# The output projection as three products of exact f16 halves

**Profiler page.** The page is one execution under the profiler, slowest core; times in us unless marked ns, Lnnn a source line. Parts: engine busy times, 40 slices in busy tenths (PEclk is TensorE's granted clock), DMA queues, the critical chain, the costliest instruction groups (busy, mean ns, idle before and its releaser), DMA issues.

```text
span 630.2 us, 32811 instructions; the slowest of 8 cores (617.1 to 630.2 us)
## 1 busy us (share of the span) xinstructions
PE 551.1 (87%) x14450; PEld 395.7 (63%) x14450; DVE 509.2 (81%) x1247; ACT 320.8 (51%) x922; POOL 285.0 (45%) x411
## 2 busy tenths in 40 slices
PE   1998998788787988999899988999899989889995
PEld 0783677566656765577656874587558765655531
DVE  1399789998998699997999899779989799965552
ACT  2858538444655376435843583337643673324421
POOL 4016021719862446536472457244662754264241
PEclk9998999799997999999999998999999999959997
DMA  6800100200011001100110000110100010011001
GB/s 166 272 4 1 34 4 5 70 5 3 5 35 37 3 4 37 36 21 20 38 37 20 21 13 28 36 36 5 38 3 20 22 36 4 21 53 38 20 34 50
DMA packets 10323, 21.04 MB, mean 33 GB/s; under 512 B 963, under 2 KB 963, under 8 KB 10182
## 3 DMA queue, kind: packets, MB, share of 16 engines
q1 hardware_dynamic: 10182, 18.95, 9.4%
HBM read 14.75 MB, written 4.19 MB: 30 GB/s over the span
## 4 chain that ended last, share of the span: by engine, by line
PE 68%; issue 12%; DVE 11%; ACT 5%; POOL 2%; DMA 1%; SPq 0%; POOLq 0%; ACTq 0%; DVEq 0%
PE bank L657 9%; PE bank L544 7%; PE chain_ps L611 7%; PE bank L545 6%; PE bank L677 6%; PE bank L546 6%; PE bank L601 5%; PE o_ps L611 5%; PE bank L535 4%; PE state_ps L611 3%; DVE acc L1125 3%; DVE inv L1216 3%; DVE outer L1212 2%; PE chain_ps L621 2%; ACT acc L812 1%
## 5 line engine op out<-in xcount | busy, mean ns | idle before, releaser
L1125 DVE SCALAR_TENSOR_TENSOR acc<-bank,taps,acc 128x253 f32<-128x253 f32 (+2 forms) x252 | 104.1, 471 | 0.0
L1216 DVE TENSOR_TENSOR inv<-inv,outer 128x30 f32<-128x30 f32 (+14 forms) x240 | 87.1, 363 | 8.0
L1212 DVE TENSOR_TENSOR outer<-inv 128x30 f32<-128x30 f32 (+14 forms) x240 | 87.3, 364 | 6.8
L847 ACT ACTIVATE u_sb<-chain_ps 128x128 f32<-128x128 f32 x64 | 17.9, 280 | 110.0 <-PE chain_ps L611 109.9
L657 PE MATMUL bank<-w_o,o_gated 128*128 128x512 f32 x128 | 68.8, 655 | 1.3 <-issue 1.3
L677 PE MATMUL bank<-w_f,late_rows 128*128 128x512 f32 x128 | 65.9, 641 | 0.0
L1567 POOL TENSOR_TENSOR o_rstd<-o_var,minus_half 128x16 f32<-128x16 f32 x16 | 46.5, 2918 | 22.9 <-DVE o_var L1238 22.9
L1553 POOL TENSOR_TENSOR neg_b_gram<-neg_b_gram,mask_rows 128x256 f32<-128x256 f32 x32 | 22.7, 728 | 61.7 <-DVE neg_b_gram L1173 61.7
L924 ACT ACTIVATE grid_q<-z_q,inv_scale 128x32 fp8e4<-128x32 f32 x224 | 48.9, 315 | 0.0
L1539 POOL TENSOR_TENSOR kv_tok<-v_tok,k_norm 128x1024 f32<-128x1024 f32 x8 | 15.3, 1911 | 71.9 <-issue 71.9
L601 PE MATMUL bank<-kq 32*32 32x64 f32 x2048 | 37.5, 215 | 11.2 <-issue 11.1
(11 more groups left out here) (248 smaller groups left out, 1523.9 us busy)
## 6 DMA issues: line engine op xcount, KB each, us to landing
x_in<-in_x_dram SPq DMA_DIRECT2D x8, 512.0 KB, 3.8
late_rows<-in_x_dram SPq DMA_DIRECT2D x7, 512.0 KB, 3.8
out_dram<-late_rows SPq DMA_DIRECT2D x12, 256.0 KB, 2.1
late_rows<-in_L_attn_Wk_dram SPq DMA_DIRECT2D x4, 256.0 KB, 6.4
late_rows<-in_L_attn_Wq_dram SPq DMA_DIRECT2D x4, 256.0 KB, 8.1
late_rows<-in_L_attn_Wv_dram SPq DMA_DIRECT2D x4, 256.0 KB, 9.5
late_rows<-in_L_attn_Wg_dram SPq DMA_DIRECT2D x4, 256.0 KB, 9.6
z_q<-in_L_ffn_weight_dram SPq DMA_DIRECT2D x2, 512.0 KB, 7.5
```

The costliest lines, as they stand in the source:

```text
L1125: dve.scalar_tensor_tensor(a[:, m, lag:], b[:, m, 0:G - lag], taps_of(g)[:, t, 2 * half + m, j:j + 1], a[:, m, lag:], ALU.mult, ALU.add).t ...
L1212: dve.tensor_tensor(o, inv[:, j + 1:, j:j + 1].broadcast_to([P, n, j]), inv[:, j:j + 1, 0:j].broadcast_to([P, n, j]), ALU.mult).then_inc(s ...
L1216: dve.tensor_tensor(inv[:, j + 1:, 0:j], inv[:, j + 1:, 0:j], o, ALU.add).then_inc(s.sem, 1)
```

**Timings so far.**

| what | value |
|---|---|
| measured time, median of 3 runs | 631.34 us (630.37 to 632.57) |
| profiled execution: time of all cores | 632.15 us |
| span of the slowest core (core 6) | 630.2 us |
| mean granted TensorE clock, core 6 | 0.963 of full speed |
| TensorE matmuls (PE) busy | 551.1 us, 87% |
| VectorE (DVE) busy | 509.2 us, 81% |
| ScalarE (ACT) busy | 320.8 us, 51% |
| GpSimd (POOL) busy | 285.0 us, 45% |
| chain that ended last | PE 68%, issue 12%, DVE 11%, ACT 5%, POOL 2%, DMA 1% |
| largest line of that chain | PE bank L657, the output projection, 9% |

**Computes.**

```python
def reference(x, Wq, Wk, Wv, Wo, Wg, Wb, cq_w, cq_b, ck_w, ck_b, cv_w, cv_b, nw, weight, bias):
    h = layernorm(x)
    q = l2norm(silu(causal_conv1d(h @ Wq, cq_w, cq_b))) / sqrt(32)   # 16 heads of 32
    k = l2norm(silu(causal_conv1d(h @ Wk, ck_w, ck_b)))
    v = silu(causal_conv1d(h @ Wv, cv_w, cv_b))
    gate, beta = h @ Wg, sigmoid(h @ Wb)
    def step(S, q_t, k_t, v_t, b_t):            # delta rule, one token after another
        S = S + outer(k_t, (v_t - k_t @ S) * b_t)
        return S, q_t @ S
    o = scan(step)
    o = o * rsqrt(mean(o * o, head) + 1e-5) * nw * silu(gate)
    x = x + layernorm(o @ Wo)                   # the output projection
    xd, wd = mx_quantize(layernorm(x)), mx_quantize(weight)   # FP6 grid, blocks of 32
    return x + layernorm(xd @ wd.T + bias)
```

**Patch.**

`project_out` makes each f32 product out of three f16 ones: high by high, high by low, low by high. The gated heads are still multiplied out in f32; then ScalarE copies them to f16 (`high_o`), and GpSimd, or VectorE behind the bodies, subtracts that copy from them (`low_o`). Powers of two keep the halves in range: `o_rstd` gets one factor more on GpSimd, the row scale of y another. Wo is loaded ahead of Wf, its maximum is found with those of the other weights, and in body 0 ScalarE sums it, GpSimd centres and scales it and ScalarE makes its high half; GpSimd makes its low half in body 1. f32 Wo lies in the space of the second buffers of `gate` and `o_tok`.

```diff
@@ -32,6 +32,7 @@
 PARTS = 3
 GRID_UP = 2.0 ** 6
 W_UP = 2.0 ** -14
+O_UP = 2.0 ** -11
 TIE_DOWN = -2.0 ** -27
 HEADS = D // C
 CONV_B = 3 * Q4 * TAPS
@@ -78,11 +79,12 @@
 
         w_hi = {n: sb(f"w_{n}_hi", [Q4, D], F16) for n in "kqvg"}
         w_lo = {n: sb(f"w_{n}_lo", [Q4, D], F16) for n in "kqvg"}
-        w_o = sb("w_o", [Q4, D])
         w_f = sb("w_f", [Q4, D])
+        w_hi["o"] = sb("w_o_hi", [Q4, D], F16)
+        w_lo["o"] = sb("w_o_lo", [Q4, D], F16)
         w_hi["b"] = sb("w_b_hi", [Q4, P], F16)
         w_lo["b"] = sb("w_b_lo", [Q4, P], F16)
-        split_order = "kqbvg"
+        split_order = "kqbvgo"
         power = sb("power", [len(split_order)])
         inv_power = sb("inv_power", [len(split_order)])
         half_power_b = sb("half_power_b", [1])
...
@@ -142,14 +144,20 @@
         state = [sb(f"state{p}", [Q4, C]) for p in range(2)]
         rhs = sb("rhs", [Q4, C])
         u_sb = sb("u_sb", [Q4, C])
-        gate = [sb(f"gate{p}", [Q4, G]) for p in range(2)]
-        o_tok = [sb(f"o_tok{p}", [NC, Q4, C]) for p in range(2)]
+        late_pair = sb("late_pair", [2, Q4 * G])
+        gate = [sb("gate0", [Q4, G]), late_pair[:, 0].rearrange("p (q t) -> p q t", q=Q4)]
+        o_tok = [sb("o_tok0", [NC, Q4, C]), late_pair[:, 1].rearrange("p (c q v) -> p c q v", c=NC, q=Q4)]
...
 
         o_mean = sb("o_mean", [NC, Q4])
         o_var = sb("o_var", [NC, Q4])
         o_rstd = sb("o_rstd", [NC, Q4])
         o_scaled = v_tok[:].rearrange("p q c v -> p (q c v)").rearrange("p (c q v) -> p c q v", c=NC, q=Q4)
-        o_gated = sb("o_gated", [Q4, G])
+        o_hi = sb("o_hi", [Q4, G], F16)
+        o_lo = sb("o_lo", [Q4, G], F16)
+        o_up = sb("o_up", [1])
+        nw_up = sb("nw_up", [1])
+        y_down = sb("y_down", [1])
         late_rows = sb("late_rows", [8, NT * D])
         o_ch, unused_y, x_10, x_11, unused_f, x_d, _, f_sb = (late_rows[:, n].rearrange("p (s n) -> p s n", s=NT) for n in range(8))
         x_1 = [x_10, x_11]
...
@@ -397,9 +415,13 @@
             part = slice(P * n, P * n + P)
             eng.wait_ge(o_turned.sem, o_turned.after(g, n + 1))
             eng.wait_ge(gate_made.sem, gate_made.after(g, 2))
+            eng.tensor_tensor(o_gated[:, :, part], o_gated[:, :, part], gate[parity(g)][:, :, part], ALU.mult).then_inc(gated.sem, 1)
+
+        def low_o(eng, g, n):
+            part = slice(P * n, P * n + P)
+            eng.wait_ge(o_high_made.sem, o_high_made.after(g, n + 1))
             eng.wait_ge(y_full.sem, y_full.after(back(g, 1), n + 1))
-            eng.tensor_tensor(o_gated[:, :, part], o_ch.rearrange("p q c t -> p q (c t)")[:, :, part], gate[parity(g)][:, :, part],
-                               ALU.mult).then_inc(gated.sem, 1)
+            eng.tensor_tensor(o_lo[:, :, part], o_gated[:, :, part], o_hi[:, :, part], ALU.subtract).then_inc(o_split.sem, 1)
 
         def rows_times(eng, dst, src, scale):
 
...
@@ -452,8 +474,8 @@
             load_weight("q", Wq)
             load_weight("v", Wv)
             load_weight("g", Wg)
+            sp.dma_start(w_o, Wo.rearrange("(c p) n -> p c n", p=P)).then_inc(wo_loaded, 16)
             sp.dma_start(z_q[:], Wf[0:G].rearrange("(s p) n -> p s n", p=P)).then_inc(wf_loaded, 16)
-            sp.dma_start(w_o[:], Wo.rearrange("(c p) n -> p c n", p=P)).then_inc(wo_loaded, 16)
             sp.dma_start(bias_row[0:PARTS], bias.rearrange("(o n) -> o n", o=1).broadcast_to([PARTS, D])).then_inc(bias_loaded, 16)
 
             def load_next(i):
...
@@ -651,10 +673,13 @@
                 b = bank[bank_no[name]]
                 if kcs[0] == 0:
                     open_bank(name, body)
-                    pe.wait_ge(gated.sem, gated.after(g, n + 1))
-                    pe.wait_ge(wo_scaled, Q4)
+                    pe.wait_ge(o_split.sem, o_split.after(g, n + 1))
+                    pe.wait_ge(wo_low_made, Q4)
                 for kc in kcs:
-                    last = pe.matmul(b[:], o_gated[:, kc, P * n:P * n + P], w_o[:, kc], start=(kc == 0), stop=(kc == Q4 - 1))
+                    hi, lo = o_hi[:, kc, P * n:P * n + P], o_lo[:, kc, P * n:P * n + P]
+                    pe.matmul(b[:], hi, w_hi["o"][:, kc], start=(kc == 0), stop=False)
+                    pe.matmul(b[:], hi, w_lo["o"][:, kc], start=False, stop=False)
+                    last = pe.matmul(b[:], lo, w_hi["o"][:, kc], start=False, stop=(kc == Q4 - 1))
                 if kcs[-1] == Q4 - 1:
                     last.then_inc(y_full.sem, 1)
 
...
@@ -744,6 +769,12 @@
                 n = split_order.index(name)
                 if name == "b":
                     act.wait_ge(wb_placed, 1)
+                elif name == "o":
+                    act.wait_ge(wo_loaded, 16)
+                    act.wait_ge(params_loaded, 16)
+                    act.activation(w_lo[name][:].rearrange("p c n -> p (c n)"), w_stage[name], ACT.Abs, scale=nw_col,
+                                   accum_out=w_max[:, n:n + 1]).then_inc(max_made, 1)
+                    return
                 else:
                     for kc in range(Q4):
                         act.wait_ge(loaded[name][kc], 16)
...
@@ -834,6 +865,8 @@
             def gate_silu(g, half):
                 act.wait_ge(gated.sem, gated.after(back(g, 2), NT))
                 act.wait_ge(gate_full.sem, gate_full.after(g, half + 1))
+                if g == 1:
+                    act.wait_ge(wo_low_made, Q4)
                 act.activation(gate[parity(g)][:, 2 * half:2 * half + 2],
                                bank[bank_no[f"g{half}"]][:].rearrange("p (m t) -> p m t", m=2), ACT.Silu,
                                scale=power[:, 4:5] if g else 1.0).then_inc(gate_made.sem, 1)
...
@@ -867,9 +900,9 @@
 
             def square_row(name, g, n, full, unused):
 
-                act.wait_ge(row_scaled[name].sem, row_scaled[name].after(back(g, 1), 2 * n + 1))
+                act.wait_ge(row_scaled[name].sem, row_scaled[name].after(back(g, 1), scale_steps[name] * n + 1))
                 act.wait_ge(full.sem, full.after(g, n + 1))
-                act.activation(unused[:, n], bank[bank_no[f"{name}{n}"]][:], ACT.Square, accum_out=row_sum[name][:, n:n + 1])\
+                act.activation(unused[:, n], bank[bank_no[f"{name}{n}"]][:], ACT.Square, scale=y_down[:] if name == "y" else 1.0, accum_out=row_sum[name][:, n:n + 1])\
                    .then_inc(row_summed[name].sem, 1)
 
             def square_y(g, n):
@@ -878,13 +911,24 @@
             def square_f(g, n):
                 square_row("f", g, n, f_full, unused_f)
 
-            def sum_outputs():
-
-                act.wait_ge(lo_made, pieces_to("k"))
+            def sum_wo():
                 act.wait_ge(wo_loaded, 16)
                 for kc in range(Q4):
-                    act.wait_ge(wo_summed, kc)
-                    act.activation(unused_y[:, 0], w_o[:, kc], ACT.Copy, accum_out=wo_sum[:, kc:kc + 1]).then_inc(wo_summed, 1)
+                    act.activation(w_hi["o"][:, kc], w_o[:, kc], ACT.Copy, accum_out=wo_sum[:, kc:kc + 1]).then_inc(wo_summed, 1)
+
+            def high_wo():
+                act.wait_ge(wo_scaled, Q4)
+                act.wait_ge(wo_summed, Q4)
+                act.activation(w_hi["o"][:].rearrange("p c n -> p (c n)"), w_stage["o"], ACT.Copy).then_inc(wo_high_made, 1)
+
+            def high_o(g, n):
+                part = slice(P * n, P * n + P)
+                act.wait_ge(gated.sem, gated.after(g, n + 1))
+                act.wait_ge(y_full.sem, y_full.after(back(g, 1), n + 1))
+                act.activation(o_hi[:, :, part], o_gated[:, :, part], ACT.Copy).then_inc(o_high_made.sem, 1)
+
+            def sum_bias():
+                act.wait_ge(lo_made, pieces_to("k"))
                 act.wait_ge(bias_loaded, 16)
                 act.activation(unused_y[0:PARTS, 1], bias_row[0:PARTS], ACT.Copy, accum_out=bias_sum[0:PARTS]).then_inc(bias_summed, 1)
 
...
@@ -995,8 +1039,15 @@
                         if (end or weight_half) and 3 * c + n == 14:
                             move_d(g3, 0)
                             move_d(g3, 1)
+                        if tail and 3 * c + n == 8:
+                            for h in range(NT):
+                                high_o(g2, h)
+                        if (i, 3 * c + n) == (0, 7):
+                            sum_wo()
+                        if (i, 3 * c + n) == (0, 20):
+                            high_wo()
                         if (i, 3 * c + n) == (1, 20):
-                            sum_outputs()
+                            sum_bias()
                         if (i, 3 * c + n) == (2, 20):
                             sum_wf()
                         if (i, 3 * c + n) == (3, 3):
@@ -1014,8 +1065,14 @@
                 if n == 0:
                     for h in range(NT):
                         square_o(last - 1, h)
+                if n == 4:
+                    high_o(last - 1, 0)
                 if n in (5, 6):
                     norm_x1(last - 2, n - 5)
```

(82 more changed lines are left out.)

**Estimate beforehand.** TensorE was taken to bound the bodies, with VectorE close behind. 631.3 - 9 (bodies) - 1 (behind them) + 0.5 (group 0) = 621.8 us; predicted 621.5 us, range 614 to 629, chance 0.88 of faster by over 0.3%.

**Outcome.** The kernel now needs 1.0% more time.

The changed kernel takes 638.1 us (median of ten runs), 1.0101 times the kernel before [1.0068, 1.0134] (632.3 us beside it, ten runs). Ratios and intervals in this document leave out executions in which the cores of a die ran at a lower clock and took longer. It is 1% slower; the forecast was 621.5 us.

A forecast was written before the change was run, and what follows sets the result against it.

The forecast's parts named there:

- The price of the products: Output projection on TensorE: three f16 products take 0.66 us where one f32 product takes 0.91, saving 0.25 each.
- 9 of 12: Bodies 2 to 7: of 12 us TensorE saving, 9 arrive, as VectorE has some 6 us slack and engines hand over.
- The step that failed: Bodies: per half, a ScalarE copy (0.6 us), a GpSimd subtraction (1.3) and small steps fall to engines with 30 us free.
- The way I named as the strongest to the other side: Six bodies: TensorE waits 1.5 us each for GpSimd's low half, longer tail and start make 633 us; 0.07 slower by over 0.3%.
- a gain of 1 us: Behind the bodies: 4 us less TensorE; last half +1.3 copy and subtraction, +0.3 row scale, -1.0 shorter products; 1 us gained.
- Group 0 and body 1: Group 0: about 8 us more of ScalarE and 4 us of GpSimd, mostly in gaps, cost +0.5 us.

**Why the prediction was wrong.**

**The price of the products was right.** I counted 0.66 us for three f16 products in place of 0.91 for an f32 one; the trace after shows 0.65. With such products alone, from other operands and with nothing split, the kernel took 622.0 us, 0.980 of the kernel before, and the six bodies with an output projection took 391.6 us instead of 401.1: 9.5 us, where I had expected 9 of 12 because VectorE has little slack.

**The step that failed: that the added copies, subtractions and small steps fall to engines with 30 us free per 70, and so were priced at nothing in the bodies.** I had kept 9 us for the bodies; the change kept 1.9 (399.2 us), a miss of 7.1. The 3 us that I held back for VectorE's slack and the hand-overs are what the bare products lose already, 2.5 of 12, so that nothing was left for the added work. Free time on ScalarE and GpSimd was no measure, since VectorE, with about 64 of 70 us busy, waits for both.
- Without copies and subtractions in the bodies they took 395.2 us, 4.0 less than the change. A part of that is seen directly: two ScalarE copies (1.14 us) ahead of the squares of the queries hold VectorE 1.2 us in body 7, and without them that body is 1.3 us shorter.
- Even with every copy and subtraction of the heads left out, and the low half of Wo too, the bodies took 394.7 us, 3.1 above the bare products. What is left beside the products is Wo's earlier making and the factor steps on GpSimd. The traces show two delays of VectorE that stay: its sums of six columns take 0.35 to 0.8 us more a body, one of them 0.87 us instead of 0.16 in body 5, where one more 0.35 us step (the factor on o_rstd) puts GpSimd's multiplication beside it; and its wait for the row scale of y, which got a step more, is 1.28 us instead of 0.78 in each of bodies 2 to 6. That these two make up the 3.1 us was not run, and part of the second body ran at a lower clock in that profile.

**The way I named as the strongest to the other side came true in its outcome and not in its mechanism.** I had said that the gain is used up if TensorE waits 1.5 us in each body for the low half from GpSimd, VectorE's rhythm holds the rest, and start and tail grow. TensorE did wait (0.8 to 1.9 us in five of the six bodies). But with that wait taken away the bodies took 398.4 us, 0.8 less, which is within the spread of kernels with the same bodies: when TensorE stopped waiting, VectorE set the rhythm.

**Behind the bodies, a gain of 1 us was forecast and 6.1 us were lost: a miss as large as that in the bodies.** I counted the copy and the subtraction (+1.3), the row scale (+0.3) and the shorter products (-1.0) for the last half alone.
- The wait was sized right and the products were not. On core 0 TensorE waited 2.69 us before the last twelve products instead of 1.37, its clock fell to the lower of its two levels, and the twelve took 4.16 us, where they take 2.59 at the higher one and eight f32 records had taken 3.51: +0.65 us instead of -1.0. The same happened on seven of eight cores.
- The last eight records of the linear layer took 5.4 us or more on all cores. Before, they took 3.7 on five cores and about 6.5 on three, so that this part of the loss fell only on cores that had not had it already: on the slowest core before, the tail grew by 3.0 us and not 6.1.
- I had left out what lies ahead of the last half. The median time from the last turn of the inverse to the start of the last projection grew by 3.6 us, of which the longer wait is 1.35.
- Without copy and subtraction behind the bodies the stretch was 79.2 us, against 83.5 in the change and 77.4 before; with copy and subtraction, but TensorE kept busy with idle products through the waits, it was 80.2 and the kernel 634.7 us. The two overlap and can't be added. Putting f32 products back there, without copy and subtraction, did not help (83.9 us): on four of eight cores they came at the lower clock, behind a wait of 2.1 us whose cause stays open.

**Group 0 and body 1 were counted at +0.5 us and cost 3.** Body 1 is 2.6 us longer. Without GpSimd's four subtractions for the low half of Wo it was 1.5 us shorter: they run beside two of VectorE's sums of two SBUF operands, which take 1 us each instead of 0.15. I had counted engine time in gaps, not what it does to the neighbour. The other 1.1 us was not run.

**Main cause.** What is added around the products delays VectorE, and TensorE behind the bodies, by more than the cheaper products give. The products give -9.5 us in the bodies. Against that stand +7.6 us there (4.0 go with the copies and subtractions, about 3 stay without them), +2.6 in body 1 (1.5 of it the subtractions for the low half of Wo), +6.1 in the tail (4.3 of it copy and subtraction) and +0.5 at the start. So 9.8 of these 16.8 us went away in runs that left a piece of the split out, stage by stage. With all of it left out at once the kernel went from 1.010 of before to 0.997, some 8 us by these ratios.

**What stays open.** With every copy and subtraction left out the kernel is at 0.997 of before [0.9936, 1.0005], the bare products at 0.980. Bodies (3.1 us) and tail (0.8 us) explain 4 of the 11 us between them. The rest lies in the start and body 1, which ran at a low clock in that profile and in which the making of Wo in group 0 wasn't taken out by itself. These two kernels ran on different chips, and on the second the kernel before took 638.8 us and has no profile, so the clock's part in this rest isn't known.

**What to carry to other kernels.**

Where two engines are both about 90% busy, cheaper work on one gives its saving only if nothing is added that the other waits for; ask what each added operation stands in front of, not whether its engine has time. Short VectorE operations with two SBUF operands took nearly as long here as the GpSimd operation beside them (0.95 and 1.08 us beside 1.13), so a small step on GpSimd can move a large one onto them. In the latency-bound end of a kernel, steps ahead of a product can also cost the clock at which it runs; filling the waits with idle products won back 3.3 us here. And where the slowest core sets the time, look at it and not only at the median of the cores.

**What the hardware showed that I had not expected.**

- TensorE's clock at the end goes with the wait before the last projection, but not strictly. Behind waits of 1.30 to 1.70 us the projection ran at the higher level on all cores (32 in four kernels), behind 1.98 to 2.11 us at the lower one on four of eight cores, and behind 2.69 to 2.80 us on seven of eight in the change and on 30 of 40 in all five kernels with copy and subtraction there and no filling.
- VectorE operations of 0.15 to 0.35 us with two SBUF operands took 0.87 to 1.99 us beside a GpSimd operation. This line is the kernel before, body 1 of core 0, where the same operation takes 0.32 us in most groups and GpSimd ran a 1.91 us multiplication from 138.14:

```profile
138.23 1.99 DVE L1216 TENSOR_TENSOR inv<-inv,outer 128x150 f32<-128x150 f32 x1
```

- TensorE's wait for the low half, from GpSimd in the bodies and from VectorE behind them, reads "issue" in these traces (1.13 and 2.69 us), so the view of waits alone does not name the split.
